# Second feed-forward of a two-layer block: the last half of output columns in two groups of four token tiles

**Trace summary.** One profiled execution on the slowest core, in us unless ns is written; L12 is line 12 of the kernel. 1 busy time (PEld: TensorE's weight loads), 2 busy tenths in 40 slices (PEclk: granted clock), 3 DMA queues, 4 the chain that ended last, 5 costly groups with the idle time before them and its releaser, 6 DMA issues.

```text
span 2419.9 us, 37999 instructions; the slowest of 8 cores (2410.2 to 2419.9 us)
## 1 busy us (share of the span) xinstructions
PE 2149.8 (89%) x11934; PEld 844.2 (35%) x12069; DVE 1315.0 (54%) x2168; ACT 1368.4 (57%) x1387; POOL 346.3 (14%) x658
## 2 busy tenths in 40 slices
PE   3778888889699999899899999999988789999994
PEld 1322222222344444444433333333323344444441
DVE  4467766667776237201546665655665677444213
ACT  2157667776476325400579999999984466017302
POOL 2100000001532112000300000000003562130002
PEclk9899989999999999999999999999999899999997
DMA  7120001015077772221122221222240257732224
GB/s 190 32 58 16 16 21 23 16 32 159 18 217 213 232 183 70 70 70 44 19 44 66 72 62 57 66 71 67 60 108 18 81 180 219 239 118 79 79 74 152
DMA packets 138151, 218.42 MB, mean 90 GB/s; under 512 B 31876, under 2 KB 69540, under 8 KB 137960
## 3 DMA queue, kind: packets, MB, share of 16 engines
q1 hardware_dynamic: 101400, 168.27, 23.8%
q0 software_dynamic: 36560, 47.72, 8.2%
HBM read 180.56 MB, written 41.94 MB: 92 GB/s over the span
## 4 chain that ended last, share of the span: by engine, by line
PE 69%; DVE 11%; issue 7%; ACT 7%; POOL 3%; DMA 2%; DVEq 0%; ACTq 0%; POOLq 0%; SPq 0%
PE psA L1110 10%; PE psB L1148 9%; PE psA L1148 9%; PE psB L1594 5%; PE psA L1643 5%; PE psB L1110 4%; PE psB L1655 4%; PE psA L729 4%; PE psB L1659 4%; ACT pbuf L913 3%; PE psB L748 3%; PE psA L326 2%; PE psB L752 2%; PE psA L718 2%; PE psA L682 1%
## 5 line engine op out<-in xcount | busy, mean ns | idle before, releaser
L1857 ACT ACTIVATE pbuf<-psA,negb 128x1024 bf16<-128x1024 f32 x512 | 549.7, 1120 | 44.4 <-PE psA L1643 43.1
L913 ACT ACTIVATE pbuf<-psA,nb 128x1024 bf16<-128x1024 f32 (+1 forms) x320 | 300.8, 984 | 113.1 <-PE psA L729 110.5
L1110 PE MATMUL psA<-xT,wb 128*128 128x512 bf16 x1379 | 312.9, 380 | 12.5 <-ACT hbuf L1348 4.8
L1148 PE MATMUL psA<-wb,hbuf 128*128 128x512 bf16 x1002 | 262.4, 379 | 2.6 <-DVE s_ss L1314 1.3
L1148 PE MATMUL psB<-wb,hbuf 128*128 128x512 bf16 x1006 | 263.1, 380 | 0.9
L1655 PE MATMUL psB<-pbuf,v_km 128*64 128x512 bf16 x1024 | 200.9, 386 | 10.8 <-DVE acc L1749 6.4
L1643 PE MATMUL psA<-qpair,kpair 64*128 64x512 bf16 x1024 | 200.2, 386 | 7.6 <-ACT pbuf L1857 2.8
L1659 PE MATMUL psB<-pbuf,ones 128*64 128x512 bf16 x1024 | 198.7, 381 | 0.0
L1110 PEld LDWEIGHTS psA<-xT,wb 128*128 128x128 bf16 x1408 | 136.9, 98 | 176.0 <-issue 16.4
L839 DVE TENSOR_SCALAR pbuf<-pbuf 128x1024 bf16<-128x1024 bf16 (+1 forms) x320 | 118.9, 372 | 109.6 <-ACT pbuf L913 109.4
L729 PE MATMUL psA<-qA,kA 96*128 96x512 bf16 (+1 forms) x320 | 117.6, 367 | 43.4 <-DVE kA L821 21.1
(11 more groups left out here) (222 smaller groups left out, 2951.2 us busy)
## 6 DMA issues: line engine op xcount, KB each, us to landing
wq_scr<-wb POOLq DMA_DIRECT2D x128, 256.0 KB, 5.4
wb<-wq_scr SPq DMA_DIRECT2D x128, 256.0 KB, 2.6
wraw<-w1t SPq DMA_DIRECT2D x32, 512.0 KB, 6.8
wraw<-w2t SPq DMA_DIRECT2D x32, 512.0 KB, 7.1
al_wf<-wupt SPq DMA_DIRECT2D x64, 256.0 KB, 2.7
al_wf<-wdnt SPq DMA_DIRECT2D x64, 256.0 KB, 2.6
wraw<-wupt SPq DMA_DIRECT2D x32, 512.0 KB, 5.1
wraw<-wdnt SPq DMA_DIRECT2D x32, 512.0 KB, 5.4
```

What stands on the lines that cost most here:

```text
L913: e.activation(k.pbuf[it.e % NP0][:].rearrange("p (h c) -> p h c", c=512)[:, :, it.off:512], slot.rearrange("p (h c) -> p h c", c=512)[:, ...
L1110: mm = e.matmul(ff_pair(k, hc)[:, th * 512:(th + 1) * 512], f.wb[(p * 64 + 2 * hg + c // 4) % NW][:, (c % 4) * 256 + hx * 128:(c % 4) * 25 ...
L1148: return e.matmul(ff_bank(k, tt), f.hbuf[:, hc * 1024 + tt * 128:hc * 1024 + (tt + 1) * 128], w[:, (hc % 2) * 512:(hc % 2 + 1) * 512], sta ...
L1857: e.activation(k.pbuf1[n % NP1][:], k.psA[:, (n % 2) * 1024:(n % 2 + 1) * 1024], AF.Exp, scale=1.0, bias=k.negb[j % 2][:]).then_inc(k.s["a ...
```

**Starting point.**

- time, median of 3 runs: 2423.32 us (2422.8 to 2427.53)
- the profiled execution: its time, its span: 2421.46 us, 2419.9 us
- spans of the eight cores: 2410.2 to 2419.9 us
- TensorE busy (matmul): 2149.8 us, 89%
- VectorE, ScalarE, GpSimd busy: 54%, 57%, 14%
- chain that ended last: PE 69%, DVE 11%, issue 7%, ACT 7%, POOL 3%, DMA 2%
- down projection, L1148, in all: 262.4 us (psA) and 263.1 us (psB)

**Computes.**

```python
def _ternary_linear(x, w):
    alpha = jnp.mean(jnp.abs(w))
    w_t = jnp.sign(w) * (jnp.abs(w) > 0.5 * alpha).astype(w.dtype)
    w_q = w + jax.lax.stop_gradient(w_t - w)
    d = x.shape[-1]
    rms = jnp.sqrt(jnp.sum(x * x, axis=-1, keepdims=True)) / jnp.sqrt(jnp.asarray(d, x.dtype))
    x_norm = x / (rms + EPS)
    return jnp.einsum('bsd,fd->bsf', x_norm, w_q)
h = jax.nn.gelu(_ternary_linear(x, w_up), approximate=False)
return _ternary_linear(h, w_down)
...
x = x + _layernorm(_L1_attn_ref(_layernorm(x, axis=-1), ...), axis=-1)
x = x + _layernorm(_L1_ffn_ref(_layernorm(x, axis=-1), L1_ffn_w_up, L1_ffn_w_down), axis=-1)
```

**Change tried.** In the second pass of the second feed-forward, the second half of output columns is summed for four tiles (4 to 7, in psB) over all 32 hidden chunks, and then for the other four (0 to 3, in psA). The 16 weight units of that half are loaded once for each group, 80 loads in place of 64. The copies, statistics, scaling and adds of the first group stand ahead of the copies of the second in the programs of VectorE and ScalarE. The first group's result goes to two buffers of raw weights instead of the hidden columns' memory. The row sums borrow the same bank, now in the first group, which doesn't use it.

```diff
--- before.py
+++ after.py
@@ -188,6 +188,7 @@
             f.wb = [R.take(f"wb{b}{i}", 128, 1024, BF16) for i in range(4)]
         mid = R.at
         f.hbuf = R.take(f"hbuf{b}", 128, 32 * 1024, BF16)
+        f.last = b == 1
         f.raw = [R.take(f"wraw{b}{i}", 128, 1024, F32) for i in range(NRAW)]
         if b == 0:
             f.wqi = [R.take(f"wqi{b}{i}", 128, 1024, I8) for i in range(2)]
...
@@ -932,7 +934,7 @@
     if i < 32:
         return "t_up", (b * 2 + p) * 32 + (i // 2) * 2 + 2
     oh, hp = divmod(i - 32, 16)
-    return "t_dn", ((b * 2 + p) * 2 + oh) * 23 + (hp + 1 if hp < 15 else 23)
+    return "t_dn", ((b * 2 + p) * 2 + oh) * 23 + (hp + 1 if hp < 15 else 19 if b and p and oh else 23)
 
 
 def ff_slot_loads(b, v):
@@ -977,13 +979,15 @@
             e.wait_ge(k.s["v_nm"], 32)
             e.dma_start(out=k.b1r[:], in_=k.h["b1"].rearrange("(c p) -> c p", p=128)).then_inc(k.s["b_ld"], 16)
             e.dma_start(out=k.b2r[:], in_=k.h["b2"].rearrange("(o d) -> o d", o=1)).then_inc(k.s["b_ld"], 16)
-    for i in range(64):
-        v = 64 + i
-        sem, n = ff_used(b, (v - NW) // 64, (v - NW) % 64)
+    for v in range(64, 144 if b else 128):
+        i = v - 64 if v < 128 else v - 80
+        sem, n = ff_used(b, (v - NW) // 64, (v - NW) % 64) if v - NW < 128 else (
+            "t_dn", 161 + 19 + v - NW - 128 + 1)
         e.wait_ge(k.s[sem], n)
         if v - NW < 64:
             e.wait_ge(k.s[f"ws{(v - NW) % NW}"], ff_slot_stores(b, v - NW))
-        e.wait_ge(k.s[f"ws{i % NW}"], ff_slot_stores(b, i))
+        if v < 128:
+            e.wait_ge(k.s[f"ws{i % NW}"], ff_slot_stores(b, i))
         e.dma_start(out=f.wb[v % NW][:], in_=f.wq[i]).then_inc(k.s[f"wl{v % NW}"], 16)
 
 
@@ -1119,8 +1123,12 @@
                 post_transpose(e, k, b, 5 + hg)
             if b == 0 and p and 7 <= hg < 15:
                 l1_transpose(e, k, hg - 7)
-        for oh in range(2):
-            ff_down(e, k, b, f, p, oh)
+        ff_down(e, k, b, f, p, 0)
+        if b and p:
+            for part in range(2):
+                ff_down_last(e, k, f, part)
+        else:
+            ff_down(e, k, b, f, p, 1)
 
 
 def ff_down(e, k, b, f, p, oh):
@@ -1177,6 +1185,41 @@
             mm.then_inc(k.s["t_dn"], 1)
 
 
+def ff_down_last(e, k, f, part):
+
+    def tile(hc, tt):
+        w = f.wb[(112 + part * 16 + hc // 2) % NW]
+        return e.matmul(ff_bank(k, tt), f.hbuf[:, hc * 1024 + tt * 128:hc * 1024 + (tt + 1) * 128],
+                        w[:, (hc % 2) * 512:(hc % 2 + 1) * 512], start=(hc == 0), stop=(hc == 31))
+
+    for hp in range(16):
+        v = 112 + part * 16 + hp
+        e.wait_ge(k.s[f"wl{v % NW}"], ff_slot_loads(1, v))
+        for hx in range(2):
+            hc = 2 * hp + hx
+            for tt in TILES[4 * part:4 * part + 4]:
+                if hc == 0:
+                    if tt == TILES[7]:
+                        e.wait_ge(k.s["v_r2"], 2)
+                    else:
+                        e.wait_ge(*ff_taken(k, 1, 1, 0, tt))
+                mm = tile(hc, tt)
+                if hc == 31:
+                    mm.then_inc(k.s["t_dn"], 1)
+        if part == 0 and hp == 0:
+
+            mm.then_inc(k.s["t_dn"], 1)
+            tt = TILES[7]
+            e.wait_ge(*ff_taken(k, 1, 1, 0, tt))
+            e.wait_ge(k.s["v_acc"], 64)
+            for x in range(8):
+                mm = e.matmul(ff_bank(k, tt)[:, x:x + 1], k.acc[:, x * 128:(x + 1) * 128], k.ones_cf[:],
+                              start=True, stop=True)
+            mm.then_inc(k.s["t_rm"], 1)
+        elif hp < 15:
+            mm.then_inc(k.s["t_dn"], 1)
+
+
 def ff_quant1(e, k, b, f, i):
 
     e.wait_ge(k.s[f"wr{i % NRAW}"], 16 * (b * 16 + i // NRAW + 1))
@@ -1212,16 +1255,27 @@
 
 def ff_half(f, p, oh, tt):
 
+
+    if f.last and p and oh and tt in TILES[:4]:
+        return f.raw[(tt - TILES[0]) // 2][:, (tt - TILES[0]) % 2 * 512:((tt - TILES[0]) % 2 + 1) * 512]
     mem = f.xT[p][:] if oh == 0 else f.hbuf[:, 23 * 1024:31 * 1024]
     return mem.bitcast(F32)[:, tt * 512:(tt + 1) * 512]
 
 
-def ff_copy_out(e, k, b, f, p, oh, mine):
-
-    for x, tt in enumerate(TILES):
+def ff_summed(b, p, oh, x):
+
+    if b and p and oh:
+        return 161 + (x // 4) * 19 + 16 + x % 4
+    return ((b * 2 + p) * 2 + oh) * 23 + 16 + x
+
+
+def ff_copy_out(e, k, b, f, p, oh, mine, lo=0, hi=8):
+
+    for x in range(lo, hi):
+        tt = TILES[x]
         if x % 2 != mine:
             continue
-        e.wait_ge(k.s["t_dn"], ((b * 2 + p) * 2 + oh) * 23 + 16 + x)
+        e.wait_ge(k.s["t_dn"], ff_summed(b, p, oh, x))
         if mine == 0:
             e.activation(ff_half(f, p, oh, tt), ff_bank(k, tt), AF.Identity).then_inc(k.s["a_o"], 1)
         else:
@@ -1312,7 +1366,17 @@
                     if p:
                         e.wait_ge(k.s["g_r"], 1)
                     e.tensor_copy(k.ss[:], ff_bank(k, TILES[7])[:, 0:8]).then_inc(k.s["v_r2"], 1)
-            ff_copy_out(e, k, b, f, p, oh, 1)
+            if not (b and p and oh):
+                ff_copy_out(e, k, b, f, p, oh, 1)
+        if b and p:
+            for part in range(2):
+                ff_copy_out(e, k, b, f, p, 1, 1, 4 * part, 4 * part + 4)
+                for x in range(4 * part, 4 * part + 6):
+                    if x < 4 * part + 4:
+                        ff_half_stats(e, k, b, f, p, 1, x)
+                    if x >= 4 * part + 2:
+                        ff_add(e, k, b, f, 1, x - 2)
+            continue
         for x in range(8 + 2 * p):
             if x < 8:
                 ff_half_stats(e, k, b, f, p, 1, x)
@@ -1361,10 +1425,13 @@
                 i = 32 + oh * 16 + hp + AHEAD
                 if b == 0 and p == 0 and i < 64:
                     ff_quant2_act(e, k, b, f, i)
-            ff_copy_out(e, k, b, f, p, oh, 0)
+            if not (b and p and oh):
+                ff_copy_out(e, k, b, f, p, oh, 0)
     if b == 1:
-        for x in range(8):
-            ff_normalise(e, k, b, f, 1, x)
+        for part in range(2):
+            ff_copy_out(e, k, b, f, 1, 1, 0, 4 * part, 4 * part + 4)
+            for x in range(4 * part, 4 * part + 4):
+                ff_normalise(e, k, b, f, 1, x)
```

**Estimate beforehand.** TensorE was taken as the limit up to its last product, with only the drain behind it. Savings of 10.7, 0.60 and 0.2 us sum to 11.5, less 0.5 for a late store: 2412.3 us, range 2408 to 2418.

**Effect.** Faster: a run takes 0.61% less time than it did.

The changed kernel took 2410.49 us (median, 2409.04 to 2412.48) against 2423.06 us before (2422.71 to 2427.53): a ratio of 0.9939, 95% interval [0.9913, 0.9965]. The profiled execution took 2409.04 us with a span of 2407.4 us on its slowest core, now core 6 (2400.1 to 2407.4 us over the cores). The median is 12.6 us lower, the span 12.5 us.

What follows compares the result with a forecast made beforehand.

Steps and rivals of the forecast that it cites:

- The term of 10.7 us: Drain behind TensorE's last product: two of its pairs of tiles go, 2 x 5.36 = 10.7 us saved.
- The term for the shorter copies: Copies out of PSUM: four tiles in place of eight save perhaps 0.2 us.
- TensorE's wait of 0.60 us: At the row sums: TensorE no longer waits 0.60 us for their copy, as the borrowed bank is needed only later.
- The loads: Weights of the half: 148 GB/s wanted in place of 74; a load has about 8.6 us and lands in 2.6.
- the case that loads come one after the other: Weights of the half: 32 loads at 2.6 us take 83 us against TensorE's 55; about 2440 us; slower given 0.04.
- The stores: Queued behind all loads: start some 10 us before TensorE's end; twelve tiles take 17 us, done about the fifth tile's readiness.
- The 0.5 us that the prediction took off for a late last store: End of the kernel: 0.5 us taken off the gain in case the last store comes late.

**Why the prediction was right, with two small terms off.**

The prediction put the kernel at 2412.3 us, in a range of 2408 to 2418 us; it took 2410.49 us against 2423.06 before, ratio 0.9939 [0.9913, 0.9965].

**The main cause** of the gain is the drain behind the last product. Before, all eight tiles of the last half went through statistics, root, scaling and add when TensorE had nothing left to do, 25.22 us from the last product to the last add. Now the first four go through it while TensorE makes the products of the other four: their last add ends 13.1 us before the end of the last product, and the drain is 14.08 us. This is shown twice. With the first four tiles summed and copied just as now, but everything behind the copies held until the end, the drain was 24.90 us and the kernel took as long as before (ratio 1.0006 [0.9971, 1.0042]). With two of the four held the drain was 19.47 us, halfway; the time, 2417.60 us, ratio 0.9976 [0.9926, 1.0025], is too uncertain to say more.

**The term of 10.7 us**, two pairs of tiles at 5.36 us each read from the adds of the old trace, held: the drain fell by 11.14 us, which is 10.72 and 0.42. The pair takes 5.36 us in the new trace too. It could be read so simply since the three engines of the drain (VectorE, GpSimd, ScalarE) work in a fixed pattern, a pair of tiles at a time, that ends in the same way whether eight tiles go through it or four: from the start of the last pair's first add to the end of the last add it is 3.11 us in both traces.

**The term for the shorter copies**, 0.2 us for four tiles copied in place of eight, was too small: 0.42 us. Some 0.32 of it is that the statistics now start 0.88 us behind the last product, where it was 1.20 us before: VectorE had four tiles to copy out of PSUM ahead of them, and now it has two. Another 0.08 lies between the first statistics and the first add (4.81 us before, 4.73 now); the reason is open.

**TensorE's wait of 0.60 us** for the copy of the row sums went as forecast: the trace has 0.60 us idle before and none now, and TensorE's part of the half fell from 57.86 to 57.17 us, 0.69 in all. No run shows what the other 0.09 is. With the wait put back in the new order, TensorE's part took 59.60 us and not the expected 57.8, since the granted clock fell behind it (below), so that the term of 0.60 rests on the traces before and after and not on an experiment.

**The loads** kept pace, as forecast. At 153 GB/s (forecast: 148) TensorE was busy 19.89 of 20.00 us, as at 69 GB/s before; a load still landed 2.6 us after its issue in the median, while one was needed for every eight products, 1.73 us, so more than one was under way at a time. That is why the case that loads come one after the other (2440 us) didn't come.

**The stores** were the nearest to going wrong. They stand behind all loads in one queue, and so the sixteen of them started at 2375.08 us, 9.9 us ahead of the end of the last product (forecast: some 10). The DMA engines were then full from 2380 on at the latest, at 349 to 365 GB/s in stretches of 5 us, until about 2397, when the backlog was gone, 2 us ahead of the end of the last add; the last two stores went as their tiles were made. The first twelve stores, to which the prediction gave 17 us, took nearer 19 (an estimate from the bytes of these stretches), so that the stores of the fifth and the sixth tile had to wait behind them. The 0.5 us that the prediction took off for a late last store weren't needed: from the last add to the end it is 8.37 us, and was 8.43. The rate of the backlog is near the limit of about 358 GB/s for one core and HBM that the Trainium skill gives (DMA: Bandwidth & Descriptors, Specifications); in slices of 0.33 us behind 2395 the trace goes above it, up to 429 GB/s at the end of the backlog and 454 in the stores that follow.

Term by term the prediction had 11.0 us (10.7, 0.2 and 0.6, less 0.5), and the traces show 11.9: 0.69 on TensorE, 11.14 in the drain and 0.06 behind the last add. The other 0.6 us of the 12.5 us between the two profiled spans is the time at which the slowest core reaches this half; it lies before the changed code, and no step of the prediction had it.

**What to carry to other kernels.**

When the last stage works on all tiles at once, everything behind it is exposed at the end; splitting the last stage by tiles hides the drain of the first part under the work of the second, and the gain is the drain's rate (here 5.36 us a pair) times the tiles moved, as long as weights can be loaded again at the doubled rate. Read that rate from the drain's steady pattern, and check what else is queued for the end: here the stores had their backlog gone only some 2 us before the end of the last add, so that a smaller second group may well meet them (not tried). Hold the moved work back in an experiment, leaving the order of TensorE and the loads as they are: it shows directly what the overlap is worth.

**What the runs showed of the hardware that was not expected.**

A wait of 0.60 us on TensorE cost 2.43 us. In one run of the changed kernel TensorE was made to wait, right behind the row sums, until VectorE had copied them. There it did eight products of 512 columns, sixteen of one column (1.90 us), stood idle for 0.60 us, and then worked at the lower of its two clock levels for a few us: the granted clock was 0.60 and 0.54 in two stretches of 2 us, against 1.00 ahead of them and behind them. These are the windows of core 1 of that run (stretch; length, busy time and count of PE, PEld, DVE, ACT, POOL; granted clock, DMA share, GB/s):

```profile
2347.00:2349.00 2.00, 1.50 (x14) 1.42 (x13) 0.32 (x2) 0.00 (x0) 0.00 (x0) 1.00 0.56 154
2349.00:2351.00 2.00, 1.90 (x6) 0.77 (x7) 2.00 (x4) 0.00 (x0) 1.78 (x2) 0.60 0.01 4
2351.00:2353.00 2.00, 2.00 (x7) 0.73 (x6) 2.00 (x4) 0.00 (x0) 1.69 (x3) 0.54 0.00 0
2353.00:2355.00 2.00, 2.00 (x11) 0.92 (x10) 0.04 (x1) 0.00 (x0) 0.58 (x2) 1.00 0.55 131
```

It was no accident of one core: from the row sums to the last product it was 57.86 to 57.91 us on the eight cores of that run, though they reached this place up to 24 us apart, and 55.44 to 55.45 on the eight cores of the changed kernel without the wait. In the kernel before, the same wait of 0.60 us behind the same sixteen one-column products, with fourteen products of the half ahead of them in place of eight, left the clock at 1.00 (core 2, the wait in the middle row); from the row sums to the last product all eight cores agree there, at 54.83 to 54.84 us:

```profile
2328.00:2330.00 2.00, 2.00 (x18) 1.85 (x16) 0.00 (x0) 0.00 (x0) 0.00 (x0) 1.00 0.00 0
2330.00:2332.00 2.00, 1.40 (x9) 0.75 (x9) 1.54 (x4) 0.00 (x0) 1.01 (x2) 1.00 0.00 0
2332.00:2334.00 2.00, 2.00 (x11) 0.94 (x10) 2.00 (x4) 0.00 (x0) 1.69 (x3) 1.00 0.61 136
```

Why it falls in one and not in the other isn't settled by these runs, the more as there is only one execution of the new order with the wait. The Trainium skill says that a monitor of TensorE's activity gates its clock between two levels, half and full (TensorE: Matmul & The Clock Gate, What's actually happening); the rows agree with the levels, 1.00 at work and 0.50 in the stretches from 5 us behind the last product of the changed kernel on, and don't show what made the clock fall here.
